# Taking the two halves of a swapped convolution result back on the way out, instead of copying its input across the partitions

## The chip, the cores and the metric

The kernel runs on one core of one Trainium2 chip. The metric is the device time of one execution in microseconds (us); lower is better. The kernel before takes 3551.16 us, the median of 3 runs (3546.42 to 3553.47). The profile is one further execution of 3549.22 us.

## The reference, cut to what matters

The input `x` is float32, 32 images x 384 channels x 64 x 64. Two layers follow each other, and each adds a depthwise convolution of its group-normalised input:

```
def _gn(v, G=32, eps=1e-5):            # groups of 12 channels
    g = v.reshape(B_, G, C_ // G, H_, W_)
    m = jnp.mean(g, axis=(2, 3, 4), keepdims=True)
    s = jnp.var(g, axis=(2, 3, 4), keepdims=True)
    return ((g - m) / jnp.sqrt(s + eps)).reshape(v.shape)

x = x + _L0_conv_ref(_gn(x), L0_conv_offset)   # shift by whole pixels, 3x3 depthwise
x = x + _L1_conv_ref(_gn(x), w77, b77, w53, b53, w35, b35, w7w, w7h, w5w, w5h)
                                               # the sum of these is one 7x7 depthwise, plus a bias
return x
```

## The kernel before

**Tiles.** The 64 rows of a picture lie on 64 partitions, so two channels fill 128: one on the lower half (partitions 0 to 63), one on the upper. A *unit* is one group of 12 channels in 8 images; there are 32 groups x 4 = 128 units, and four units in a row share their weights. A unit is cut into three *duos* of four channels. A duo has two pairs, s = 0 and s = 1, of 512 columns each (8 images x 64 pixels), two channels to a pair. 384 duos in all.

**A convolution on TensorE.** The rows of a picture are the contracted dimension: a 64x64 band matrix holds a column of the kernel, and its horizontal taps are matmuls with the columns moved by one. Numbers are split in fp16 into a high and a low part (`HL0`, `HL1`), and three products are added (high x high, high x low, low x high). One channel only needs a 64x64 quadrant of the array, so `conv` (line 669) issues four matmuls for each tap, one to each quadrant: `tiles` (line 660) lists (pair, row half read, column half written). The first pair goes straight (lower to lower, upper to upper). The second pair has the other two quadrants, lower to upper and upper to lower. So that its result still lands on its own half, its input is copied to the opposite half beforehand: `HS0` and `HS1` are such copies of the second pair of `HL0` and `HL1`. A duo takes 36 matmuls for the first layer (`l0`, into `ps_l0`) and 84 + 4 for the second (`l1`, into `ps_l1_a` and `ps_l1_b` in turn).

**The copies.** SP issues them as DMAs from SBUF to SBUF: `swap0` (line 220) and `swap1` (line 225), each one DMA up and one down, in groups of one or two duos. They wait until GpSimd has written the low part, and TensorE waits for them in `l0` (line 690) and `l1` (line 709).

**The turns.** Every engine has its own program in a fixed order, written out over *turns* t, three to a step s (t = 3s + a). In turn t TensorE does `l0(t)`, then `l1(t - 7)`, and when a = 1 also `sums(s)` (line 667), a small matmul that adds the statistics over the partitions. TensorE takes its instructions in order, so in `sums` it waits for VectorE with everything behind it.

- VectorE in turn t: with a = 2 first `variances(s)`; then `residual(t - 8)` (line 613, adds the scaled result of the second layer to `X`); with a = 2 `shifts(s)`; then `evacuate(t)` (line 606, adds the first layer's result to `X`); then with a = 0 or 1 eight `bn_stats` (line 539), and with a = 1 five small instructions (`row_sums`) that release `sums`. Once in four units it also writes new band matrices (`l0_matrix` line 603, `unfold` line 594).
- ScalarE in step s: `root` (the scale), `norm1` (8 instructions, line 374), then `high1`, `high0` and the eight of `norm0` (fp16 high parts, lines 408 and 393).
- GpSimd: the low parts, `low1` (line 341) and `low0` (line 336), each an instruction of 1024 columns.
- SP: in each turn the store of a finished duo (line 216), the load of the duo nine turns ahead (line 207), and the copies between them.

Of the kernel before, what the change touches and what calls it, by code (L numbers as in the profile page):

```python
# [5 lines left out]
def conv_block_kernel(nc, x, offset, w77, b77, w53, b53, w35, b35, w7w, w7h, w5w, w5h, out):  # L6
# [10 lines left out]
    P = 128  # L17
# [45 lines left out]
    with ctx:  # L63
# [79 lines left out]
        swapped0 = [sem(f"swapped0_{n}") for n in range(2)]  # L143
        swapped1 = [[sem(f"swapped1_{n}{m}") for m in range(2)] for n in range(2)]
# [27 lines left out]
        out_ready = sem("out_ready")  # L172
# [28 lines left out]
        def _(sp):  # L201
# [18 lines left out]
            def swap0(u, group, qs):  # L220
                sp.wait_ge(lo0_ready, u * NQ + qs.stop)
                sp.dma_start(HS0[upper, qs, :, :], HL0[lower, qs, :, 1, :]).then_inc(swapped0[group], 16)  # L222
                sp.dma_start(HS0[lower, qs, :, :], HL0[upper, qs, :, 1, :]).then_inc(swapped0[group], 16)

            def swap1(u, group, qs):
                b = u % 2
                sp.wait_ge(lo1_ready, u * NQ + qs.stop)
                sp.dma_start(HS1[upper, b, qs, :, :], HL1[lower, b, qs, :, 1, :]).then_inc(swapped1[b][group], 16)  # L228
                sp.dma_start(HS1[lower, b, qs, :, :], HL1[upper, b, qs, :, 1, :]).then_inc(swapped1[b][group], 16)

            def load_hankel(n):
                if n >= 2:
                    sp.wait_ge(wt_ready, n - 1)
                for rows, first, step in ((lower, 0, 3), (upper, 1, 1)):
                    sp.dma_start(HK[rows, n % 2, :, 0:ROW],
                                 bass.AP(tensor=hankel_d.tensor, offset=(n * CH + first) * ROWD,
                                         ap=[[1, H], [step * ROWD, 2], [1, ROW]])).then_inc(hankel_loaded[n % 2], 16)
# [80 lines left out]
        def _(pool):  # L318
# [24 lines left out]
            for s in range(-3, NU + 2):  # L343
                if live(s - 1):
                    low1(s - 1, 0)
                if live(s + 1):
                    low0(s + 1, 2)
                if live(s - 1):
                    low1(s - 1, 1)
                    low1(s - 1, 2)  # L350
                if live(s + 2):
                    low0(s + 2, 0)
                    low0(s + 2, 1)

        @block.scalar
        def _(act):
# [54 lines left out]
            for s in range(-2, NU + 2):  # L411
                if live(s + 2) or live(s - 1):
                    root(s)
                if live(s - 1):
                    norm1(s - 1)
                    high1(s - 1, 0)
                if live(s + 1):
                    high0(s + 1, 2)
                if live(s - 1):
                    high1(s - 1, 1)  # L420
                    high1(s - 1, 2)
                if live(s + 2):
# [5 lines left out]
        def _(dve):  # L428
# [177 lines left out]
            def evacuate(d):  # L606
                u, q = duo(d)
                dve.wait_ge(l0_done, d + 1)
                dve.scalar_tensor_tensor(xduo(u, q), ps_l0[:, :, :].rearrange("p s n -> p (s n)"),  # L609
                                         1.0 / (ACT_SCALE * L0_SCALE), xduo(u, q), ALU.mult, ALU.add)\  # L610
                    .then_inc(x1_ready, 1)

            def residual(d):
# [4 lines left out]
                for s in range(2):  # L618
                    v = xduo(u, q)[:, s * PIX:(s + 1) * PIX]
                    n = (u // NO) * NPAIR + 2 * q + s  # L620
                    ins = dve.scalar_tensor_tensor(v, ps_l1[d % 2][:, s, :], SCALE[:, n:n + 1], v, ALU.mult, ALU.add)  # L621
                ins.then_inc(out_ready, 1)
# [36 lines left out]
        def _(pe):  # L659
# [9 lines left out]
            def conv(d, ps, taps, passes, done):  # L669
# [3 lines left out]
                for t in range(len(passes) * taps):  # L673
                    plain, crossed, weight = passes[t // taps]
                    j = (reach, *(n for n in range(taps) if n != reach))[t % taps]
                    x0, x1 = max(0, reach - j), min(W, W + reach - j)
                    for s, r, to in tiles:
                        rows, cols = slice(r * H, (r + 1) * H), slice(to * H, (to + 1) * H)
                        v = (plain, crossed)[s][rows, :].rearrange("p (i x) -> p i x", i=NI)
# [6 lines left out]
            def l0(d):  # L686
# [3 lines left out]
                pe.wait_ge(swapped0[q // 2], 32 * (u + 1))  # L690
# [8 lines left out]
                h, l = ((HL0[:, q, n, 0, :], HS0[:, q, n, :]) for n in range(2))  # L699
                conv(d, ps_l0, T0, ((*h, high), (*h, low), (*l, high)), l0_done)  # L700

            def l1(d):
# [15 lines left out]
                h, l = ((HL1[:, b, q, n, 0, :], HS1[:, b, q, n, :]) for n in range(2))  # L718
# [38 lines left out]
```

## Time and profile before

| | |
|---|---|
| median of 3 runs | 3551.16 us |
| profiled execution | 3549.22 us, of which the span from the first to the last instruction is 3547.4 us |
| TensorE matmul busy | 2806.3 us (79%) |
| VectorE busy | 2334.2 us (66%) |
| ScalarE busy | 2048.2 us (58%) |
| GpSimd busy | 1628.2 us (46%) |
| DMA queue of the kernel | 666.22 MB, 86.9% of 16 engines |
| mean granted TensorE clock | 0.940 |

Times in the trace count from the first instruction. PE is TensorE, DVE is VectorE, ACT is ScalarE, POOL is GpSimd, and SPq is the queue of SP. No engine is busy all the time, so the share of busy time alone doesn't say what bounds the kernel; the waits and the order of the turns do. The trace leaves the digit out of names such as `HS0`, `HL1` or `ps_l0`: both copies read `HS<-HL`.

### The profile page before, as it was taken

How to read it: one execution, taken by the hardware profiler on the slowest of the kernel's cores; microseconds unless marked ns; L12 is line 12 of the kernel's file. 1: busy time of each engine (PE TensorE's matmuls, PEld its weight loads, DVE VectorE, ACT ScalarE, POOL GpSimd, SP SyncE). 2: the span in 40 equal slices, each digit the busy share in tenths (PEclk: the TensorE clock that was granted, in tenths of full speed). 3: DMA queues.
4: the chain of work that ended last, by engine and by line, in shares of the span. 5: the costliest groups of instructions: out<-in, count | busy, mean ns of one | idle time of the engine just before them, and what ended most of it. 6: DMA issues, size and time to landing. Idle time of an engine off the chain costs nothing.

```text
span 3547.4 us, 111383 instructions
## 1 busy us (share of the span) xinstructions
PE 2806.3 (79%) x47878; PEld 1696.0 (48%) x47878; DVE 2334.2 (66%) x5012; ACT 2048.2 (58%) x2951; POOL 1628.2 (46%) x777
## 2 busy tenths in 40 slices
PE   1677887887887878787788877887877888778888
PEld 0344454444554445454445444454544444445555
DVE  5666676666676666766666666666666666666774
ACT  2555655665655556665566555656655665556563
POOL 2444544444544444454445444544444444445443
PEclk9899999999999999999999999999999999999999
DMA  6798898999998888998989888999899888899985
GB/s 125 150 201 187 184 202 196 194 200 197 195 205 186 193 185 195 207 197 189 200 196 195 184 190 191 195 199 202 194 194 195 192 191 187 183 197 195 203 193 130
DMA packets 1918908, 673.35 MB, mean 190 GB/s; under 512 B 1696626, under 2 KB 1893458, under 8 KB 1918418
## 3 DMA queue, kind: packets, MB, share of 16 engines
q1 hardware_dynamic: 1918418, 666.22, 86.9%
q8 instruction: 380, 6.23, 0.7%
q14 instruction: 110, 0.90, 0.1%
HBM read 262.39 MB, written 202.33 MB: 131 GB/s over the span
## 4 chain that ended last, share of the span: by engine, by line
PE 29%; SPq 22%; DVE 18%; DMA 15%; ACT 6%; POOL 6%; issue 4%; DVEq 0%; POOLq 0%; ACTq 0%
DMA HS<-HL 14%; PE ps_l_a L681 10%; PE ps_l_b L681 10%; DVE BN L539 9%; SPq L207 8%; PE ps_l L681 7%; ACT N L374 5%; SPq L216 4%; SPq L228 4%; POOL HL L341 4%; DVE X L621 3%; POOL HL L336 2%; SPq L222 2%; DVE X L609 2%; ACT HL L408 1%
## 5 line engine op out<-in xcount | busy, mean ns | idle before, releaser
L374 ACT ACTIVATE N<-X,COEF 128x384 f32<-128x384 f32 x2048 | 1253.2, 694 | 347.7 <-POOL HL L336 200.0
L341 POOL TENSOR_TENSOR HL<-N,HL 128x1024 f16<-128x1024 f32 x384 | 815.7, 2139 | 1362.7 <-ACT HL L408 1362.7
L681 PE MATMUL ps_l_a<-HL,WT 64*64 64x488 f16 (+3 forms) x8064 | 972.3, 397 | 250.0 <-DMA HS<-HL 249.2
L681 PE MATMUL ps_l_b<-HL,WT 64*64 64x488 f16 (+3 forms) x8064 | 964.2, 394 | 224.4 <-DMA HS<-HL 223.7
L336 POOL TENSOR_TENSOR HL<-N,HL 128x1024 f16<-128x1024 f16 x384 | 816.9, 2134 | 535.0 <-ACT HL L393 508.5
L681 PE MATMUL ps_l_a<-HS,WT 64*64 64x488 f16 (+3 forms) x8064 | 969.6, 397 | 0.0
L539 DVE BATCH_NORM_STATS2 BN<-X 128x6 f32<-128x384 f32 x2048 | 964.7, 544 | 0.1
L681 PE MATMUL ps_l_b<-HS,WT 64*64 64x488 f16 (+3 forms) x8064 | 962.0, 395 | 0.0
L681 PE MATMUL ps_l<-HL,MY 64*64 64x504 f16 (+1 forms) x6912 | 826.1, 380 | 40.2 <-DVE X L609 21.2
L681 PEld LDWEIGHTS ps_l_a<-HL,WT 64*64 64x64 f16 x8064 | 557.3, 113 | 620.6 <-issue 354.4
L681 PEld LDWEIGHTS ps_l_b<-HL,WT 64*64 64x64 f16 x8064 | 556.4, 113 | 592.9 <-issue 332.0
L681 PE MATMUL ps_l<-HS,MY 64*64 64x504 f16 (+1 forms) x6912 | 820.8, 380 | 0.2 <-issue 0.2
L621 DVE SCALAR_TENSOR_TENSOR X<-ps_l_a,SCALE,X 128x512 f32<-128x512 f32 x384 | 264.0, 729 | 486.5 <-PE ps_l_a L722 486.5
L681 PEld LDWEIGHTS ps_l<-HL,MY 64*64 64x64 f16 x6912 | 423.4, 108 | 317.9 <-issue 52.9
L609 DVE SCALAR_TENSOR_TENSOR X<-ps_l,X 128x1024 f32<-128x1024 f32 x384 | 469.8, 1223 | 146.2 <-PE ps_l L681 126.1
L393 ACT ACTIVATE HL<-N 128x1024 f16 x384 | 397.8, 1049 | 275.7 <-PE ps_l L681 241.9
L621 DVE SCALAR_TENSOR_TENSOR X<-ps_l_b,SCALE,X 128x512 f32<-128x512 f32 x384 | 264.0, 729 | 444.6 <-PE ps_l_b L722 444.6
L368 ACT ACTIVATE COEF<-RS 128x16 f32<-128x16 f32 (+1 forms) x131 | 28.2, 216 | 839.3 <-DVE RS L578 822.2
L681 PEld LDWEIGHTS ps_l_a<-HS,WT 64*64 64x64 f16 x8064 | 462.2, 114 | 3.4
L681 PEld LDWEIGHTS ps_l_b<-HS,WT 64*64 64x64 f16 x8064 | 459.2, 113 | 0.0
L408 ACT ACTIVATE HL<-N 128x1024 f16<-128x1024 f32 x384 | 389.4, 1046 | 4.1
L681 PEld LDWEIGHTS ps_l<-HS,MY 64*64 64x64 f16 x6912 | 370.5, 108 | 2.5 <-issue 1.0
(84 smaller groups left out, 773.0 us busy)
## 6 DMA issues: line engine op xcount, KB each, us to landing
X<-in_x_dram SPq DMA_DIRECT2D x768, 256.0 KB, 4.8
out_dram<-X SPq DMA_DIRECT2D x768, 256.0 KB, 4.3
HS<-HL SPq DMA_DIRECT2D x512, 256.0 KB, 5.4
HS<-HL SPq DMA_DIRECT2D x512, 128.0 KB, 3.8
HK<-hankel_scratch SPq DMA_DIRECT2D x192, 261.0 KB, 5.4
HM<-shift_scratch SPq DMA_DIRECT2D x64, 144.0 KB, 4.3
hankel_scratch<-N SPq DMA_DIRECT2D x1, 830.2 KB, 4.2
shift_scratch<-MHL SPq DMA_DIRECT2D x1, 144.0 KB, 7.9
```

The source lines that it names most:

```text
L207: sp.dma_start(xduo(u, q)[:, s * PIX:(s + 1) * PIX].rearrange("p (i x) -> p i x", i=NI), x_v[u % NO, (u // NO) * NPAIR + 2 * q + s]).then_ ...
L216: sp.dma_start(out_v[u % NO, (u // NO) * NPAIR + 2 * q + s], xduo(u, q)[:, s * PIX:(s + 1) * PIX].rearrange("p (i x) -> p i x", i=NI))\
L228: sp.dma_start(HS1[upper, b, qs, :, :], HL1[lower, b, qs, :, 1, :]).then_inc(swapped1[b][group], 16)
L336: pool.tensor_tensor(l, v[:, :, 0:W], h, ALU.subtract).then_inc(lo0_ready, 1)
L341: pool.tensor_tensor(l, N1[:, q * DUO:(q + 1) * DUO], h, ALU.subtract).then_inc(lo1_ready, 1)
L374: ins = act.activation(dst[:, :, i, :], src[:, :, i, :], IDENT, scale=COEF[:, s % 2, 0, n:n + 1], bias=COEF[:, s % 2, 1, n:n + 1])
L393: act.activation(HL0[:, q, 0, :, :].rearrange("p s (i x) -> p (s i) x", x=W), v[:, :, 0:W], IDENT)\
L408: act.activation(HL1[:, u % 2, q, 0, :, :].rearrange("p s n -> p (s n)"), N1[:, q * DUO:(q + 1) * DUO], IDENT).then_inc(h1_ready, 1)
L539: ins = dve.bn_stats(BN[:, kind, i, :], src[:, :, i, :])
L609: dve.scalar_tensor_tensor(xduo(u, q), ps_l0[:, :, :].rearrange("p s n -> p (s n)"), 1.0 / (ACT_SCALE * L0_SCALE), xduo(u, q), ALU.mult, A ...
L621: ins = dve.scalar_tensor_tensor(v, ps_l1[d % 2][:, s, :], SCALE[:, n:n + 1], v, ALU.mult, ALU.add)
L681: ins = pe.matmul(o[:, :, x0:x1], weight(s, j)[rows, :], v[:, :, x0 + j - reach:x1 + j - reach], start=(t == 0), stop=(done is not None an ...
```

## The change

The copies `HS0` and `HS1` with their DMAs, semaphores and waits are gone. TensorE reads the second pair from `HL0` and `HL1` where it lies, so its result lands on the opposite half of PSUM, and whoever takes it out writes it to the right half:

- First layer: `evacuate` is three VectorE instructions in place of one, the first pair on 128 partitions, then the two halves of the second pair, each from the opposite half of PSUM.
- Second layer: `residual` on VectorE keeps the first pair alone. The second pair is done by a new `second` on ScalarE (two instructions of 64 partitions, scaled, into a new float32 tile `Z` with two places) and a new `add` on GpSimd (one instruction, `Z` onto `X`).
- SP stores the first pair when VectorE has added it, the second when GpSimd has. `l1` waits until both `residual` and `second` have emptied the PSUM tile that it fills.
- The weights of the second layer are loaded so that each band matrix lies on the half where its channel now is (`load_hankel`).

```
-            def swap0(u, group, qs): ...      # both with their DMAs and calls
-            def swap1(u, group, qs): ...
...
@@ store
+                    sp.wait_ge(out_ready[s], d + 1)
...
@@ gpsimd
+            def add(d):
+                u, q = duo(d)
+                v = xduo(u, q)[:, PIX:DUO]
+                pool.wait_ge(z_ready, d + 1)
+                pool.tensor_tensor(v, Z[:, d % 2, :], v, ALU.add).then_inc(out_ready[1], 1)
...
@@ scalar
+            def second(d):
...
+                act.wait_ge(conv_done, d + 1)
+                if d > 1:
+                    act.wait_ge(out_ready[1], d - 1)
+                n = (u // NO) * NPAIR + 2 * q + 1
+                for to, rows in ((lower, upper), (upper, lower)):
+                    ins = act.activation(Z[to, d % 2, :], ps_l1[d % 2][rows, 1, :], IDENT, scale=SCALE[to, n:n + 1])
+                ins.then_inc(z_ready, 1)
...
@@ vector, evacuate
-                dve.scalar_tensor_tensor(xduo(u, q), ps_l0[:, :, :].rearrange("p s n -> p (s n)"),
-                                         1.0 / (ACT_SCALE * L0_SCALE), xduo(u, q), ALU.mult, ALU.add)\
-                    .then_inc(x1_ready, 1)
+                v = xduo(u, q)
+                for to, rows, s in ((slice(0, P), slice(0, P), 0), (lower, upper, 1), (upper, lower, 1)):
+                    cols = slice(s * PIX, (s + 1) * PIX)
+                    ins = dve.scalar_tensor_tensor(v[to, cols], ps_l0[rows, s, :], 1.0 / (ACT_SCALE * L0_SCALE),
+                                                   v[to, cols], ALU.mult, ALU.add)
+                ins.then_inc(x1_ready, 1)
@@ vector, residual
-                for s in range(2):
-                    v = xduo(u, q)[:, s * PIX:(s + 1) * PIX]
...
+                v = xduo(u, q)[:, 0:PIX]
+                n = (u // NO) * NPAIR + 2 * q
+                dve.scalar_tensor_tensor(v, ps_l1[d % 2][:, 0, :], SCALE[:, n:n + 1], v, ALU.mult, ALU.add)\
+                    .then_inc(out_ready[0], 1)
...
@@ tensor, l0 and l1
-                pe.wait_ge(swapped0[q // 2], 32 * (u + 1))
-                pe.wait_ge(swapped1[b][(q + 1) // 2], 32 * (u // 2 + 1))
-                    pe.wait_ge(out_ready, d - 1)
+                    pe.wait_ge(out_ready[0], d - 1)
+                    pe.wait_ge(z_ready, d - 1)
-                h, l = ((HL1[:, b, q, n, 0, :], HS1[:, b, q, n, :]) for n in range(2))
+                h, l = ((HL1[:, b, q, n, 0, :], HL1[:, b, q, n, 1, :]) for n in range(2))
```

The order on VectorE, before: the turns a = 0 and a = 1 of a unit, up to the last small instruction of `row_sums`.

```order
L621 SCALAR_TENSOR_TENSOR X<-ps_l_b,SCALE,X 128x512 x2
L609 SCALAR_TENSOR_TENSOR X<-ps_l,X 128x1024
L539 BN_STATS BN<-X 128x6 x8
L621 SCALAR_TENSOR_TENSOR X<-ps_l_a,SCALE,X 128x512 x2
L609 SCALAR_TENSOR_TENSOR X<-ps_l,X 128x1024
L539 BN_STATS BN<-X 128x6 x8
L563 TENSOR_SCALAR ps_mom<-BN 128x16x2
```

The same place on VectorE after the change (line 628 is `residual`, 617 `evacuate`, 544 the statistics).

```order
L628 SCALAR_TENSOR_TENSOR X<-ps_l_b,SCALE,X 128x512
L617 SCALAR_TENSOR_TENSOR X<-ps_l,X 128x512
L617 SCALAR_TENSOR_TENSOR X<-ps_l,X 64x512 x2
L544 BN_STATS BN<-X 128x6 x8
L628 SCALAR_TENSOR_TENSOR X<-ps_l_a,SCALE,X 128x512
L617 SCALAR_TENSOR_TENSOR X<-ps_l,X 128x512
L617 SCALAR_TENSOR_TENSOR X<-ps_l,X 64x512 x2
L544 BN_STATS BN<-X 128x6 x8
```

Each turn has one instruction of `residual` less and two of `evacuate` more, ahead of the statistics. On ScalarE, before, one step from `root` to the next `root`:

```order
L368 ACTIVATE COEF<-RS 128x16
L374 ACTIVATE N1<-X,COEF 128x6x64 x8
L408 ACTIVATE HL1<-N1 128x1024
L393 ACTIVATE HL0<-N0 128x1024
L408 ACTIVATE HL1<-N1 128x1024 x2
L374 ACTIVATE N0<-X,COEF 128x6x64 x8
L393 ACTIVATE HL0<-N0 128x1024 x2
```

The same step on ScalarE after (line 407 is `second`, 355 `root`, 361 `norm1` and `norm0`, 395 `high1`, 380 `high0`).

```order
L407 ACTIVATE Z<-ps_l1_a,SCALE 64x512 x2
L355 ACTIVATE COEF<-RS 128x16
L361 ACTIVATE N1<-X,COEF 128x6x64 x8
L395 ACTIVATE HL1<-N1 128x1024
L407 ACTIVATE Z<-ps_l1_b,SCALE 64x512 x2
L380 ACTIVATE HL0<-N0 128x1024
L395 ACTIVATE HL1<-N1 128x1024 x2
L407 ACTIVATE Z<-ps_l1_a,SCALE 64x512 x2
L361 ACTIVATE N0<-X,COEF 128x6x64 x8
L380 ACTIVATE HL0<-N0 128x1024 x2
```

A `second` stands ahead of `root`, after the first `high1`, and ahead of `norm0`: six instructions more in a step. GpSimd gets an `add` (line 322) ahead of the first `low1`, ahead of the first `low0`, and after the third `low1`.

## Rows read from the trace of the kernel before

**Rows 1.** The page: chain by engine, DMA packets, the kernel's queue, the copies' issues.
```profile
PE 29%; SPq 22%; DVE 18%; DMA 15%; ACT 6%; POOL 6%; issue 4%; DVEq 0%; POOLq 0%; ACTq 0%
...
DMA packets 1918908, 673.35 MB, mean 190 GB/s; under 512 B 1696626, under 2 KB 1893458, under 8 KB 1918418
...
q1 hardware_dynamic: 1918418, 666.22, 86.9%
...
HS<-HL SPq DMA_DIRECT2D x512, 256.0 KB, 5.4
HS<-HL SPq DMA_DIRECT2D x512, 128.0 KB, 3.8
```

**Rows 2.** Waits: who waited for whom, us in total, times, longest.
```profile
PE ps_l_a L681 <- DMA HS<-HL: 249.2, 68, 7.9
...
PE ps_l_b L681 <- DMA HS<-HL: 223.7, 87, 5.5
PE ps_sum L667 <- DVE SUMS L567: 220.5, 109, 26.5
```

**Rows 3.** Windows of two units: length, busy per engine, PEclk, DMA share, GB/s.
```profile
1038.38:1062.77 24.39, 20.77 (x378) 13.17 (x378) 16.94 (x36) 15.91 (x23) 12.66 (x6) 1.00 1.04 216
1062.77:1094.30 31.53, 23.59 (x390) 13.32 (x392) 20.24 (x43) 16.02 (x23) 12.67 (x6) 0.89 0.84 181
```

**Rows 4.** Timeline of TensorE: start, us, instruction, idle before it.
```profile
1047.52 0.41 PE L681 MATMUL ps_l<-HL,MY 64*64 64x512 f16 x2
...
1054.14 0.41 PE L681 MATMUL ps_l<-HL,MY 64*64 64x512 f16 x2
...
1062.33 0.41 PE L667 MATMUL ps_sum<-SUMS,PAR 128*128 128x32 f32 x2 [0.89 <-DVE SUMS L567]
1062.67 0.40 PE L681 MATMUL ps_l<-HL,MY 64*64 64x512 f16 x2
```

**Rows 5.** Timeline of VectorE, the same unit.
```profile
1054.54 1.39 DVE L621 SCALAR_TENSOR_TENSOR X<-ps_l_a,SCALE,X 128x512 f32<-128x512 f32 x2
1056.33 1.23 DVE L609 SCALAR_TENSOR_TENSOR X<-ps_l,X 128x1024 f32<-128x1024 f32 x1 [0.40 <-PE ps_l L681]
1057.47 3.77 DVE L539 BATCH_NORM_STATS2 BN<-X 128x6 f32<-128x384 f32 x8
1061.27 0.20 DVE L563 TENSOR_SCALAR ps_mom<-BN 128x32 f32<-128x32 f32 x1
```

**Rows 6.** Timeline of VectorE, a unit with new band matrices.
```profile
1084.78 1.20 DVE L594 COPY WT<-HK 128x960 f16<-128x960 f16 x2
1085.90 1.40 DVE L621 SCALAR_TENSOR_TENSOR X<-ps_l_b,SCALE,X 128x512 f32<-128x512 f32 x2
```

**Rows 7.** Line 603: durations min/median/max in ns.
```profile
L603 DVE TENSOR_SCALAR MY<-HM,MASK x96: 301/310/2124, 48.1 to 3400.7; 128x384 f16<-128x384 f16 x96
```

**Rows 8.** Clock after an idle stretch: TensorE's timeline.
```profile
695.02 0.41 PE L667 MATMUL ps_sum<-SUMS,PAR 128*128 128x32 f32 x2 [2.40 <-DVE SUMS L567]
```

**Rows 9.** Window just behind it, columns as in Rows 3.
```profile
695.40:704.10 8.70, 8.43 (x129) 4.33 (x132) 3.96 (x11) 6.14 (x11) 0.20 (x1) 0.80 1.06 225
```

**Rows 10.** Groups by form: count, busy us, mean ns, idle before.
```profile
L374 ACT ACTIVATE N<-X,COEF 128x384 f32<-128x384 f32 x2048 | 1253.2, 694 | 347.7 <-POOL HL L336 200.0 <-DVEq L586 147.7
...
L341 POOL TENSOR_TENSOR HL<-N,HL 128x1024 f16<-128x1024 f32 x384 | 815.7, 2139 | 1362.7 <-ACT HL L408 1362.7
...
L393 ACT ACTIVATE HL<-N 128x1024 f16 x384 | 397.8, 1049 | 275.7 <-PE ps_l L681 241.9 <-issue 16.2 <-ACT N L374 14.8
```

**Rows 11.** Timeline of ScalarE: `norm1` and `norm0` of one step.
```profile
1065.29 4.89 ACT L374 ACTIVATE N<-X,COEF 128x384 f32<-128x384 f32 x8 [1.16 <-DVEq L586]
...
1075.65 4.90 ACT L374 ACTIVATE N<-X,COEF 128x384 f32<-128x384 f32 x8 [1.54 <-POOL HL L336]
```

**Rows 12.** Line 667, one pair of matmuls a unit: min/median/max ns, first and last start.
```profile
L667 PE MATMUL ps_sum<-SUMS,PAR x262: 262/297/420, 20.1 to 3511.5; 128*128 128x32 f32 x125, 128*128 128x16 f32 x6
```

**Rows 13.** Window of the start, columns as in Rows 3.
```profile
27.50:134.70 107.20, 33.31 (x432) 17.12 (x436) 58.71 (x160) 39.55 (x58) 29.52 (x14) 0.84 0.65 131
```

More of the change, by code:

```diff
@@ L142, in conv_block_kernel @@
         hankel_loaded = [sem(f"hankel_loaded{n}") for n in range(2)]
-        swapped0 = [sem(f"swapped0_{n}") for n in range(2)]
-        swapped1 = [[sem(f"swapped1_{n}{m}") for m in range(2)] for n in range(2)]
         index_ready = sem("index_ready")
@@ L171, in conv_block_kernel @@
         conv_done = sem("conv_done")
-        out_ready = sem("out_ready")
+        z_ready = sem("z_ready")
+        out_ready = [sem(f"out_ready{n}") for n in range(2)]
         START = -LOAD
@@ L218, in store @@
                         .then_inc(stored[q], 16)
[L220 to L229, printed above, removed]
             def load_hankel(n):
@@ L233, in load_hankel @@
                     sp.wait_ge(wt_ready, n - 1)
-                for rows, first, step in ((lower, 0, 3), (upper, 1, 1)):
+                for rows, first in ((lower, 0), (upper, 1)):
                     sp.dma_start(HK[rows, n % 2, :, 0:ROW],
                                  bass.AP(tensor=hankel_d.tensor, offset=(n * CH + first) * ROWD,
-                                         ap=[[1, H], [step * ROWD, 2], [1, ROW]])).then_inc(hankel_loaded[n % 2], 16)
+                                         ap=[[1, H], [2 * ROWD, 2], [1, ROW]])).then_inc(hankel_loaded[n % 2], 16)
             def load_shifts(g):
@@ L341, in low1 @@
                 pool.tensor_tensor(l, N1[:, q * DUO:(q + 1) * DUO], h, ALU.subtract).then_inc(lo1_ready, 1)
-            for s in range(-3, NU + 2):
+            def add(d):
[3 more added lines that the diff above has]
+                pool.tensor_tensor(v, Z[:, d % 2, :], v, ALU.add).then_inc(out_ready[1], 1)
+            for s in range(-3, NU + 3):
+                if there(3 * s - 6):
+                    add(3 * s - 6)
                 if live(s - 1):
                     low1(s - 1, 0)
+                if there(3 * s - 5):
+                    add(3 * s - 5)
                 if live(s + 1):
@@ L350, in _ @@
                     low1(s - 1, 2)
+                if there(3 * s - 4):
+                    add(3 * s - 4)
                 if live(s + 2):
@@ L409, in high1 @@
                                IDENT).then_inc(h1_ready, 1)
-            for s in range(-2, NU + 2):
+            def second(d):
+                u, q = duo(d)
+                if d == 0:
+                    act.wait_ge(scale_loaded, 32)
+                act.wait_ge(conv_done, d + 1)
[5 more added lines that the diff above has]
+                ins.then_inc(z_ready, 1)
+            for s in range(-2, NU + 3):
+                if there(3 * s - 6):
+                    second(3 * s - 6)
                 if live(s + 2) or live(s - 1):
@@ L416, in _ @@
                     high1(s - 1, 0)
+                if there(3 * s - 5):
+                    second(3 * s - 5)
                 if live(s + 1):
@@ L421, in _ @@
                     high1(s - 1, 2)
+                if there(3 * s - 4):
+                    second(3 * s - 4)
                 if live(s + 2):
@@ L673, in conv @@
                 for t in range(len(passes) * taps):
-                    plain, crossed, weight = passes[t // taps]
+                    first, second, weight = passes[t // taps]
                     j = (reach, *(n for n in range(taps) if n != reach))[t % taps]
@@ L678, in conv @@
                         rows, cols = slice(r * H, (r + 1) * H), slice(to * H, (to + 1) * H)
-                        v = (plain, crossed)[s][rows, :].rearrange("p (i x) -> p i x", i=NI)
+                        v = (first, second)[s][rows, :].rearrange("p (i x) -> p i x", i=NI)
                         o = ps[cols, s, :].rearrange("p (i x) -> p i x", i=NI)
@@ L698, in low @@
                     return MY[:, q, 2 * j + 1, :]
-                h, l = ((HL0[:, q, n, 0, :], HS0[:, q, n, :]) for n in range(2))
+                h, l = ((HL0[:, q, n, 0, :], HL0[:, q, n, 1, :]) for n in range(2))
                 conv(d, ps_l0, T0, ((*h, high), (*h, low), (*l, high)), l0_done)
```

19 lines of the change are left out of this document (1 added, 18 removed).

## The prediction

> **What bounds the kernel now.** I read the chain on the page first, then the waits, then two units in windows and timelines. In the chain [rows 1] the reader should see that SP's queue (22%) and the DMAs (15%) hold more of it than TensorE (29%), though they compute nothing. The waits [rows 2] say where this touches TensorE: 249.2 + 223.7 = 472.9 us for the copies `HS`, and 220.5 us in `sums` for VectorE's statistics. Nothing else of size makes TensorE wait.
>
> One unit shows the pattern. A turn without a wait takes 1054.14 - 1047.52 = 6.62 us on TensorE [rows 4], so three take 19.86. The unit in that window lasted 24.39 us, the next one 31.53, at a granted clock of 0.89 [rows 3]. In the first, the turn a = 1 starts at 1054.14 and `sums` only at 1062.33, 8.19 us later, with 0.34 more until the next turn starts [rows 4]. So 13.24 + 8.19 + 0.34 = 21.77 us are explained, and the other 2.62 are the copies. In the 31.53 us unit they are more: late copies leave TensorE idle, and then the clock falls.
>
> Where the 8.19 comes from is to be seen on VectorE [rows 5]: `evacuate` starts at 1056.33, 2.19 us into the turn, since the first layer's matmuls are only then done; the statistics start 1.14 later, the small sums at 1061.27, another 3.80 on, and TensorE has them at 1062.33, 1.06 on: 2.19 + 1.14 + 3.80 + 1.06 = 8.19. TensorE goes in order, so this stretch of VectorE is a part of the period in each unit. It's longer than the 6.62 of matmuls beside it, so whatever the change adds to it comes out in full.
>
> **The change part by part.**
>
> *The copies go.* 1024 DMAs, 512 x 256 KB and 512 x 128 KB [rows 1], and TensorE's 472.9 us of waiting for them. What is late next? After `sums`, `l0` has its low part from a step earlier; the `l1` that had to wait there is the second duo of a unit whose first duo has already run, and its low part was written by GpSimd a unit ago, since what held it was SP's queue and not GpSimd. So I put nothing in this place, and a unit without any trouble is left with the 21.77 and what VectorE adds.
>
> *`evacuate` is three pieces of 512 columns.* 1024 columns cost 1.14 us to the next instruction; two of 512 in `residual` last 1.39 together [rows 5]. A piece is therefore between 1.14 / 2 = 0.57 and 1.39 / 2 = 0.70, if the crossing halves and 64 partitions cost nothing of their own (no row shows an instruction that crosses; the other end is a rival below). I take 0.61: 1.83 in place of 1.14, +0.69 us; range +0.57 to +0.96. All of it lies in the stretch above and nothing hides it: 8.19 becomes 8.88.
>
> *`residual` has one piece in place of two*, -0.61 to -0.70. In the turn a = 1 VectorE idled 0.40 us before `evacuate` [rows 5]. The turn before it now has 0.69 more, this one 0.66 less: 0.37 are left, so the loss isn't doubled. Normal unit: 13.24 + 8.88 + 0.34 = 22.46 us.
>
> *New matrices, once in four units.* `unfold` costs 1085.90 - 1084.78 = 1.12 us [rows 6] in a turn a = 0, of which 0.37 are covered: +0.75, or 0.19 a unit. `l0_matrix` mostly lasts 310 ns, within the cover, but up to 2124 [rows 7]. GpSimd, which gets more to do, is what I suspect behind the long ones: up to 2.12 - 0.37 = 1.75 once in four units, 0 to 0.44 a unit. I take 0.10.
>
> The Trainium skill has a rule on this ("GPSIMD Engine Reference", 8. Key points): GpSimd shares its SBUF interfaces with VectorE and contends with VectorE instructions in a two-port mode or with two SBUF inputs. The spread of line 603 fits it, that of the row of `unfold` doesn't need it. `evacuate` and `residual` have one input in PSUM, so by this rule the new `add` leaves them alone, and only the 0 to 0.44 above are touched.
>
> *The clock.* `sums` now ends an idle stretch of 8.88 - 6.62 = 2.3 us, or 3.0 in the unit with `unfold`. Before, one of 2.40 us at the same place [rows 8] was followed by a window with a clock of 0.80 [rows 9], a loss of 0.20 x 8.70 = 1.74 us; at 0.89 us [rows 4] none followed until the longer wait behind it. So each unit may lose 0 to 1.74. I take one fall in seven units, 0.25 a unit: the longer gap in about every second group.
>
> *ScalarE's `second`, GpSimd's `add`.* An instruction of 384 columns takes 694 ns, one of 1024 1049 [rows 10]; in between, 512 columns take 0.69 to 1.05, by the line through both 0.77. PSUM as a source isn't in these rows. Three times two pieces: 4.6 us (4.1 to 6.3) on the 15.91 that a unit has [rows 3], 20.5 in 22.46. The waits in its order: the 1.16 ahead of `norm1` [rows 11] was mostly VectorE's `residual`, and halves; the 1.54 ahead of `norm0` [rows 11], for GpSimd, is where a `second` (1.5) now stands, though `add` delays GpSimd there by half of 2139 ns [rows 10], 1.07. That leaves about 0.6 + 20.5 = 21.1, under 22.46, and GpSimd at 12.66 + 3.2 = 15.9. The new waits in `l1` are for a tile emptied a whole turn or more before. Behind `second` on ScalarE stand `root` and `norm0`; the first is released by VectorE 1.5 us after `sums`, when a `second` that TensorE released before `sums` is done. From `sums` to the first low part of `low1` it's then about 2.2 + 4.9 + 1.0 + 2.1 = 10.2 us, and TensorE reads it 15.5 us after `sums`. Value taken: 0.
>
> The Trainium skill speaks against this part ("ScalarE: Activation LUTs", Rules for kernel authors): add and mul belong on VectorE, not ScalarE. By it the second half of `residual` would stay on VectorE; by the rows that costs 0.66 with 0.37 of cover left, 0.3 us a unit in the very stretch that TensorE waits for, some 37 us in all. So here the rows go against the rule, as ScalarE has the room.
>
> *SP and the DMA engines.* SP waits in `store` for GpSimd's `add` and holds the next load behind it. The add comes up to 6 us after `residual` did; but loads run nine turns ahead, two more than the statistics need, 13 us, so it's hidden. What would uncover it is a rival.
>
> **The sum.** 22.46 + 0.19 + 0.10 + 0.25 = 23.0 us a unit. `sums` runs 131 times between 20.1 and 3511.5 [rows 12]; the start up to 134.7 [rows 13] is first loads and weight tables, and I take 5 us off for the copies: 129.7. Then 126 periods, before (3511.5 - 134.7) / 126 = 26.8 on average, now 23.0: 2898. The tail, 3547.4 - 3511.5 = 35.9, loses a copy and wins a `second`: 32. Span 3060 us. The profiled execution had 1.8 us besides its span and lay 1.9 us below the median, so the metric is **3063 us**, 13.7% faster. Its own range, from 22.2 to 24.0 us a unit, is 2960 to 3190.
>
> **The rivals.**
>
> A. *The clock falls in every unit* (or nearly). For it: a single 2.40 us gap was enough once. Against: the page's waits hold many gaps of this place, 220.5 us in 109, 2.0 on average, with a mean clock still at 0.94. Each unit 1.74 in place of 0.25: 24.5 us, 3063 + 126 x 1.49 = 3250 us.
>
> B. *ScalarE becomes the bound.* If reading PSUM makes a piece 1.5 us, ScalarE has 15.9 + 9.0 + 0.6 = 25.5 a unit: 3063 + 126 x 2.5 = 3380 us. For it: only 1.4 us of room. Against: it needs more than the row of double the columns shows (1.05).
>
> C. *Loads become late.* The engines have been full (share 1.04 in a 24.39 us unit [rows 3]). Without the copies' 196.6 MB the share falls by bytes to 86.9 x 0.70 = 61% of the old span, 17.0 us a unit; by packets (the 196832 between 512 B and 2 KB [rows 1] are the copies) to 86.9 x 0.90 = 78%, 21.6 us a unit. Even that is under 23.0, but then with 6% to spare, and loads behind GpSimd's late `add` would show at `bn_stats`. I give it 24.5 us a unit, 3250.
>
> D. *The wait was hidden anyway.* TensorE would wait at the same place for the low part instead, and only the 5.4 us of landing [rows 1] would shrink to what GpSimd needs. Against: the part is a unit old. Half of 472.9 stays: 3300 us.
>
> E. *Slower: crossing halves is dear.* One mechanism, in `evacuate`: each of its two crossing pieces takes p. With both turns a = 0 and a = 1 filled by it, `sums` stands 4.85 + 2 x (0.61 + 2p) after the turn's start, the unit is 13.24 + 0.34 + that + 0.54 for matrices and clock. It equals the 26.8 of before at about p = 1.65 us; with p = 1.9 it's 27.8, about 3670 us. No row has such an instruction, for or against; its neighbours of 512 columns take 0.7.
>
> **Chances.** Forecast 0.70, A 0.09, B 0.06, C 0.08, D 0.04, E 0.03. The range is 2960 to 3250: it holds the forecast's own range but for a little at either end, and A and C in half of their cases. Runs of this kernel tell 0.2%, 7 us, from no change. Only E and a sliver of others end slower or at no change: faster 0.96, same 0.01, slower 0.03.
>
> **What would show it.** In the profile after: no `HS` rows; a turn still 6.62; `sums` 8.8 to 8.9 us after its turn's start, TensorE's wait there 220 growing to about 300 us, and no wait of TensorE between `l0` and `l1`; three pieces of `evacuate` 0.6 apart; `second`'s pieces under 0.8 us and the wait of `root` for VectorE still there, if short; clock near 0.98. It's wrong if TensorE waits for `z_ready`, for `low1` or for loads by way of `bn_stats`, if pieces that cross are longer than those that don't, or if units without new matrices take over 24 us.

## The result and the profile after

The changed kernel takes 3355.01 us, the median of 4 runs (3344.3 to 3355.44), against 3552.31 us for the kernel before: ratio 0.945, 95% interval 0.942 to 0.949. So it's 5.5% faster. The forecast was 3063 us and a range of 2960 to 3250; the time lies above it. The profiled execution took 3355 us with a span of 3353.4.

The page after, the lines that answer to [rows 1] and to the table of before, busy time first:

```profile
PE 2908.9 (87%) x47878; PEld 1497.0 (45%) x47878; DVE 2477.8 (74%) x5396; ACT 2579.0 (77%) x3719; POOL 2102.0 (63%) x1161
...
PEclk8889988898988899888989888998889898889989
...
q1 hardware_dynamic: 1705426, 464.83, 63.4%
...
PE 57%; DVE 40%; issue 2%; DMA 1%; SPq 0%; ACT 0%; POOL 0%; POOLq 0%; DVEq 0%; ACTq 0%
```

SP and the DMAs have left the chain: it now runs through TensorE and VectorE alone. But TensorE's matmuls are busy for 2908.9 us where it was 2806.3 before, for the same 47878 matmuls, and the granted clock is 0.899 in place of 0.940. That is the first thing to see here: matmuls that take longer, with no more of them. The trace's clock record has two levels, full (2.4 GHz) and half (1.2 GHz); a share such as 0.93 is the mean over a window, and a *fall* is a stretch at half clock.

The waits after, for [rows 2]:

```profile
PE ps_sum L674 <- DVE SUMS L572: 425.8, 128, 27.7
...
PE ps_l L688 <- DVE X L617: 11.5, 5, 2.3
...
PE ps_l_b L688 <- POOL HL L316: 0.7, 1, 0.7
```

The 472.9 us for the copies are gone and nothing has taken their place. The wait for the statistics nearly doubled, from 220.5. Where it stands, on TensorE's timeline (start, us, instruction, idle before it), the turn a = 1 of a unit without new matrices and the `sums` of the three units ahead of it:

```profile
1011.27 0.41 PE L674 MATMUL ps_sum<-SUMS,PAR 128*128 128x32 f32 x2 [2.38 <-DVE SUMS L572]
...
1036.68 0.64 PE L674 MATMUL ps_sum<-SUMS,PAR 128*128 128x32 f32 x2 [3.33 <-DVE SUMS L572]
...
1063.38 0.42 PE L674 MATMUL ps_sum<-SUMS,PAR 128*128 128x32 f32 x1 [3.52 <-DVE SUMS L572]
...
1080.07 0.38 PE L688 MATMUL ps_l<-HL,MY 64*64 64x512 f16 x4
...
1089.23 0.41 PE L674 MATMUL ps_sum<-SUMS,PAR 128*128 128x32 f32 x2 [2.38 <-DVE SUMS L572]
...
1089.57 0.41 PE L688 MATMUL ps_l<-HL,MY 64*64 64x512 f16 x4
```

From the turn's start to `sums` it's 1089.23 - 1080.07 = 9.16 us (8.19 before [rows 4], 8.88 forecast). VectorE in the same unit, for [rows 5]:

```profile
1081.44 0.73 DVE L628 SCALAR_TENSOR_TENSOR X<-ps_l_b,SCALE,X 128x512 f32<-128x512 f32 x1
1082.24 2.10 DVE L617 SCALAR_TENSOR_TENSOR X<-ps_l,X 128x512 f32<-128x512 f32 x3
1084.37 3.78 DVE L544 BATCH_NORM_STATS2 BN<-X 128x6 f32<-128x384 f32 x8
1088.18 0.20 DVE L568 TENSOR_SCALAR ps_mom<-BN 128x32 f32<-128x32 f32 x1
```

The three pieces take 1084.37 - 1082.24 = 2.13 us to the next instruction where one took 1.14: +0.99. The rest of the stretch is as before. And four units in a row, `sums` to `sums`, with the columns of [rows 3]:

```profile
1011.27:1036.68 25.41, 22.07 (x375) 11.71 (x375) 19.98 (x44) 20.91 (x31) 17.30 (x11) 0.91 0.67 147
1036.68:1063.38 26.70, 23.18 (x375) 11.65 (x375) 19.91 (x43) 19.77 (x29) 15.22 (x9) 0.88 0.55 120
1063.38:1089.23 25.85, 23.48 (x374) 11.72 (x374) 18.88 (x41) 19.67 (x29) 16.62 (x10) 0.88 0.57 125
1089.23:1113.67 24.44, 22.07 (x374) 11.88 (x374) 17.68 (x39) 20.11 (x30) 16.33 (x10) 0.93 0.82 186
```

A plain unit, the last one, takes 24.44 us where 13.24 + 9.16 + 0.34 = 22.74 are to be explained by work and wait at full clock; the missing 1.70 are the 0.07 of its clock, 0.07 x 24.44 = 1.7. No full unit has a clock of 1.00 any more: behind each of the 62 stretches of 2.38 us and the 61 longer ones ahead of `sums` the record falls.

The new work is where it was thought: ScalarE's two pieces take 683 ns each, GpSimd's add 1280 ns (forecast 1070), and TensorE waits for neither.

```profile
L322 POOL TENSOR_TENSOR X<-Z,X 128x512 f32<-128x512 f32 x384 | 491.6, 1280 | 44.1 <-ACT Z L407 44.0
L407 ACT ACTIVATE Z<-ps_l_a,SCALE 64x512 f32<-64x512 f32 x384 | 262.3, 683 | 214.6 <-PE ps_l_a L728 210.6
```

### The profile page after: what moved, and what is told of

It is laid out like the page before. It is cut to its first block, busy times and chain, and to the rows that moved or that the text cites. A ratio compares the mean times of both kernels' runs of the same rounds, so it can differ in the third digit from the quotient of the medians.

```text
span 3353.4 us, 111894 instructions
## 1 busy us (share of the span) xinstructions
PE 2908.9 (87%) x47878; PEld 1497.0 (45%) x47878; DVE 2477.8 (74%) x5396; ACT 2579.0 (77%) x3719; POOL 2102.0 (63%) x1161
## 3 DMA queue, kind: packets, MB, share of 16 engines
q1 hardware_dynamic: 1705426, 464.83, 63.4%
## 4 chain that ended last, share of the span: by engine, by line
PE 57%; DVE 40%; issue 2%; DMA 1%; SPq 0%; ACT 0%; POOL 0%; POOLq 0%; DVEq 0%; ACTq 0%
PE ps_l L688 26%; DVE BN L544 21%; PE ps_l_b L688 14%; PE ps_l_a L688 14%; DVE X L617 12%; PE ps_sum L674 2%; DVE X L628 1%; DVE MY L608 1%; DVE WT L599 1%; DVE ps_mom L568 1%; DVE ps_mom L570 1%; DVE ps_mom L569 1%; PE ps_l_a L728 1%; PE ps_l_b L728 1%; DVE SUMS L572 1%
## 5 line engine op out<-in xcount | busy, mean ns | idle before, releaser
L617 DVE SCALAR_TENSOR_TENSOR X<-ps_l,X 64x512 f32<-64x512 f32 (+1 forms) x1152 | 793.4, 689 | 409.4 <-PE ps_l L688 395.2
L688 PE MATMUL ps_l<-HL,MY 64*64 64x504 f16 (+1 forms) x13824 | 1035.2, 453 | 12.2 <-DVE X L617 11.5
L688 PEld LDWEIGHTS ps_l_b<-HL,WT 64*64 64x64 f16 x16128 | 479.0, 111 | 436.5 <-issue 66.3
L688 PEld LDWEIGHTS ps_l_a<-HL,WT 64*64 64x64 f16 x16128 | 476.2, 111 | 432.6 <-issue 63.5
L322 POOL TENSOR_TENSOR X<-Z,X 128x512 f32<-128x512 f32 x384 | 491.6, 1280 | 44.1 <-ACT Z L407 44.0
L407 ACT ACTIVATE Z<-ps_l_a,SCALE 64x512 f32<-64x512 f32 x384 | 262.3, 683 | 214.6 <-PE ps_l_a L728 210.6
L407 ACT ACTIVATE Z<-ps_l_b,SCALE 64x512 f32<-64x512 f32 x384 | 262.3, 683 | 209.4 <-PE ps_l_b L728 205.4
L628 DVE SCALAR_TENSOR_TENSOR X<-ps_l_b,SCALE,X 128x512 f32<-128x512 f32 x192 | 137.6, 717 | 205.8 <-PE ps_l_b L728 205.8
L628 DVE SCALAR_TENSOR_TENSOR X<-ps_l_a,SCALE,X 128x512 f32<-128x512 f32 x192 | 137.4, 716 | 150.4 <-PE ps_l_a L728 150.4
L599 DVE COPY WT<-HK 128x960 f16<-128x960 f16 x192 | 115.6, 644 | 1.0
```

Of the source, the lines that this page charges most:

```text
L322: pool.tensor_tensor(v, Z[:, d % 2, :], v, ALU.add).then_inc(out_ready[1], 1)
L407: ins = act.activation(Z[to, d % 2, :], ps_l1[d % 2][rows, 1, :], IDENT, scale=SCALE[to, n:n + 1])
L617: ins = dve.scalar_tensor_tensor(v[to, cols], ps_l0[rows, s, :], 1.0 / (ACT_SCALE * L0_SCALE), v[to, cols], ALU.mult, ALU.add)
L628: dve.scalar_tensor_tensor(v, ps_l1[d % 2][:, 0, :], SCALE[:, n:n + 1], v, ALU.mult, ALU.add)\
L688: ins = pe.matmul(o[:, :, x0:x1], weight(s, j)[rows, :], v[:, :, x0 + j - reach:x1 + j - reach], start=(t == 0), stop=(done is not None an ...
```

## The experiments

The theory after the result: TensorE's clock falls in every unit behind the longer idle stretch, and this, with somewhat more than forecast for the pieces and the new matrices, is the whole miss. The rival: the longer VectorE work is all of it, and the clock costs little. All ratios are to the kernel before on the same chip (3542 us in the first two groups of runs, 3537 in the last).

### Filling the idle stretch

```
+            def fill(n):
+                for _ in range(n):
+                    pe.matmul(ps_fill[:, 32:512], ONES[:, 0:P], ONES[:, 0:480], start=True, stop=True)
...
                 if a == 1 and (live(s + 2) or live(s - 1)):
+                    if there(t) and there(t - LAG):
+                        fill(10)
                     sums(s)
```

The filler writes an unused part of the PSUM bank that holds the statistics, so in the rows `ps_sum` bears the name `ps_fill`.

> The changed kernel with ten extra full-array matmuls of 480 columns (about 0.2 us each, 2.0 us together, into an unused part of a PSUM bank) on TensorE just ahead of the small statistics matmul in each full unit. They compute nothing that is used, and they end before VectorE's statistics arrive, so only the clock can change. Theory (the clock falls in every unit because TensorE is idle for 2.4 to 3.5 us ahead of the statistics, and this is what the forecast missed): clock back to about 1.0 in units with the short gap, a turn start to turn start of 22.7 us in a plain unit and 23.3 on average, 3355 - 126 x 2.3 = about 3065 us. Rival (VectorE's longer stretch and the new matrices are the whole loss, the clock costs nothing beside them): no change, 3355 us, or slower by what the filler adds.

Measured: 3081.11 us, ratio 0.870 (0.867 to 0.873), clock 0.996. Ten matmuls more in each unit made the kernel 274 us faster, 274 / 126 = 2.2 us a unit. Its timeline on TensorE, a plain unit, and then four units in windows:

```profile
1023.83 2.20 PE L679 MATMUL ps_fill<-ONES 128*128 128x480 bf16 x10
1026.26 0.41 PE L675 MATMUL ps_fill<-SUMS,PAR 128*128 128x32 f32 x2 [0.24 <-DVE SUMS L573]
```

```profile
1003.50:1026.26 22.76, 22.52 (x384) 12.01 (x385) 17.69 (x39) 20.11 (x30) 16.34 (x10) 1.00 0.93 203
1026.26:1049.98 23.72, 22.52 (x385) 11.99 (x385) 19.98 (x44) 20.91 (x31) 17.33 (x11) 1.00 0.76 167
1049.98:1074.11 24.13, 22.52 (x384) 11.99 (x385) 20.15 (x43) 19.98 (x29) 15.48 (x9) 1.00 0.60 131
1074.11:1096.88 22.77, 22.52 (x385) 12.02 (x385) 18.62 (x41) 19.58 (x29) 16.32 (x10) 1.00 0.59 130
```

`sums` still waits for VectorE, now by 0.24 us, so the filler delays nothing; the clock is 1.00, a plain unit 22.77 us, the 22.74 of the sum above. The theory is shown, the rival has fallen: the clock alone was 8% of the changed kernel's time.

### A smaller filler

> The changed kernel with three filling matmuls (0.6 us) ahead of the statistics matmul, in place of the ten of the first filler run. The idle stretch that is left is about 1.8 us in the two plain units of four and 2.7 to 2.9 in the two with new matrices. Theory (the clock falls by the length of one idle stretch, and 2.3 us is about where it begins: 1.4 us never, 2.27 in about half, 2.37 always): no fall in plain units, one in each of the others, two plain units 22.7, the others 23.8 + 1.7 = 25.5, mean 24.1: 3081 + 126 x 0.75 = about 3175 us, clock 0.95. Rival (any missing work at this place lets it fall): every unit still falls, about 3340 us.

The edit is `fill(3)` in place of `fill(10)`. Measured: 3203.7 us (0.904, 0.901 to 0.908), clock 0.952. The time is within 1% of the forecast's 3175, but not in the way it says:

```profile
1018.41 0.41 PE L675 MATMUL ps_fill<-SUMS,PAR 128*128 128x32 f32 x2 [3.03 <-DVE SUMS L573]
1041.17 0.41 PE L675 MATMUL ps_fill<-SUMS,PAR 128*128 128x32 f32 x2 [1.65 <-DVE SUMS L573]
```

The plain stretches are 1.65 us; behind 31 of 62 of them the clock record falls, which the theory excluded. And behind 13 of the 14 stretches of 3.0 us it does not; the unit behind the one above is this window (columns of [rows 3]):

```profile
1018.41:1041.17 22.76, 21.10 (x378) 11.33 (x378) 18.63 (x41) 19.60 (x29) 16.31 (x10) 1.00 0.59 130
```

So the length of this stretch alone doesn't decide. What else does stays open; that the time came out near the forecast is luck.

### One piece in `evacuate`

```
-                for to, rows, s in (...):          # three pieces
...
+                dve.scalar_tensor_tensor(xduo(u, q), ps_l0[:, :, :].rearrange("p s n -> p (s n)"),
+                                         1.0 / (ACT_SCALE * L0_SCALE), xduo(u, q), ALU.mult, ALU.add)\
+                    .then_inc(x1_ready, 1)
```

> The changed kernel with the first layer's result taken back in one instruction of 1024 columns in place of three pieces, so the second pair of the first layer is added to the wrong half (the result differs there). This gives back what the pieces added to the stretch that TensorE waits for, 2.13 - 1.14 = 1.0 us. Theory (pieces lengthen the stretch by 1.0 and with it the idle gap from 1.4 to 2.4 us, and it is the gap's length that makes the clock fall): gap 1.4 us, no fall in plain units, a plain unit 21.75 us, about 22.2 to 22.5 on average, 2930 to 2980 us. Rival (the clock falls here whatever the gap is, because TensorE has nothing else to do): 3355 - 126 x 1.0 = 3230 us with the clock still near 0.90.

Measured: 2876.44 us, ratio 0.812 (0.809 to 0.815), clock 0.996. Below even the theory's 2930. TensorE's timeline, two units in a row:

```profile
1022.22 0.41 PE L671 MATMUL ps_sum<-SUMS,PAR 128*128 128x32 f32 x2 [1.38 <-DVE SUMS L572]
...
1043.97 0.41 PE L671 MATMUL ps_sum<-SUMS,PAR 128*128 128x32 f32 x2 [1.37 <-DVE SUMS L572]
```

A plain unit is 21.75 us, exactly as summed, and a stretch of 1.38 lets the clock be; all 123 of them are alike, also those with new matrices, since what `unfold` and `l0_matrix` cost is covered again. The price of two pieces more is thus 3355 - 2876 = 479 us: 274 by the clock (from the filler run), and 205, 1.6 a unit, by VectorE, of which 1.0 is the pieces and the rest the lost cover.

### Three pieces that don't cross

```
-                for to, rows, s in ((slice(0, P), slice(0, P), 0), (lower, upper, 1), (upper, lower, 1)):
+                for to, rows, s in ((slice(0, P), slice(0, P), 0), (lower, lower, 1), (upper, upper, 1)):
```

> The changed kernel with the three pieces kept, but each half of the second pair written to its own half (the second pair of the first layer goes to the wrong channel; the result differs there). It tells crossing from the number of pieces. Theory (pieces that cross start only when the one before is done: 0.705 us apart in the trace, against 0.58 to 0.66 for straight ones): pieces 0.58 to 0.66 apart, stretch shorter by 0.15 to 0.35 us, gap 2.05 to 2.2 us, 3300 to 3340 us with the clock still falling in most units. Rival (crossing costs nothing, the number of pieces is all): pieces 0.705 apart as before, 3355 us.

Measured: 3253.46 us, ratio 0.918 (0.915 to 0.921), clock 0.93. More than the 15 to 55 us expected. VectorE, a plain turn a = 0:

```profile
1023.06 1.99 DVE L617 SCALAR_TENSOR_TENSOR X<-ps_l,X 128x512 f32<-128x512 f32 x3 [1.19 <-PE ps_l L688]
1025.08 3.78 DVE L544 BATCH_NORM_STATS2 BN<-X 128x6 f32<-128x384 f32 x8
```

Three straight pieces take 2.02 us, crossing ones 2.13: crossing costs 0.05 us each, far from the rival with 1.65 and more. But the idle stretch falls with it from 2.38 to 2.27 us, and that is enough to keep the clock in part of the units. Two units, `sums` on TensorE, and the windows behind them (the columns of [rows 9]):

```profile
1061.96 0.41 PE L674 MATMUL ps_sum<-SUMS,PAR 128*128 128x32 f32 x2 [2.27 <-DVE SUMS L572]
...
1084.61 0.41 PE L674 MATMUL ps_sum<-SUMS,PAR 128*128 128x32 f32 x2 [2.26 <-DVE SUMS L572]
```

```profile
1062.30:1071.00 8.70, 8.70 (x165) 4.83 (x168) 4.36 (x11) 7.45 (x13) 4.43 (x4) 1.00 0.80 193
1085.00:1093.70 8.70, 8.70 (x133) 4.44 (x136) 5.02 (x13) 6.89 (x12) 4.41 (x4) 0.80 0.65 143
```

The same stretch of 2.27 us once leaves the clock at 1.00 and once brings 0.80; so it went in 27 and 35 of the 62 plain units. At 2.38 us, in the changed kernel, it fell in all 62. So 0.11 us of VectorE a unit went with 102 us, of which 0.11 x 126 = 14 are its own and the rest goes with the clock (0.930 against 0.899).

### The statistics matmul a little later

```
                 if there(t):
                     l0(t)
+                if a == 2 and (live(s + 2) or live(s - 1)):
+                    sums(s)
                 if there(t - LAG):
                     l1(t - LAG)
-                if a == 1 and (live(s + 2) or live(s - 1)):
-                    sums(s)
```

> The changed kernel with the small statistics matmul issued behind the first layer's matmuls of the next turn in place of ahead of them. Nothing else is moved. Theory (TensorE's in-order wait for VectorE is both the idle stretch and the cause of the slow clock; 2.0 us of work put ahead of the wait leaves 0.4 to 1.5 us of idle): gap 0.4 us in plain units, clock 1.0, unit 20.6 to 21.5 us, 2780 to 2900 us. Rival (the statistics then come too late for ScalarE's chain, which was almost as long as the unit): TensorE waits for low1 or z_ready, units of 23 us or more, 3050 us or more.

Measured: 2829.85 us, ratio 0.799 (0.796 to 0.802), clock 0.993. This is the fastest version here, 16% below the changed kernel and 20% below the one before, with the same work. TensorE:

```profile
1032.77 0.41 PE L674 MATMUL ps_sum<-SUMS,PAR 128*128 128x32 f32 x2 [0.42 <-DVE SUMS L572]
...
1054.54 0.41 PE L674 MATMUL ps_sum<-SUMS,PAR 128*128 128x32 f32 x2 [1.39 <-DVE SUMS L572]
```

Some 2.0 us of matmuls that depend on nothing late now stand ahead of the wait; 0.42 us are left of 2.38, and the clock stays up. The chain through ScalarE has the room: TensorE's waits for the low parts come to 3.7 us in the whole run.

### Later still

`sums` behind the first of the three products of `l1(t - LAG)` in that turn.

> The changed kernel with the statistics matmul still later: behind the first of the three products (28 matmuls, 1.5 us) of the second layer in the same turn. In the run of 2830 us TensorE still idled 0.4 us in two units of four and 1.0 to 1.6 in the others ahead of it. Theory (what is left there is only this idle time, 0.4 + 0.4 + 1.4 + 1.4 in four units, and ScalarE, busy for 91% of that run, has room for it): units of 20.2 to 20.6 us, 2740 to 2790 us. Rival (ScalarE is the bound by then: 19.7 us of work a unit and its waits for VectorE's shifts): no gain, 2810 to 2860 us, with TensorE waiting for low1, low0 or z_ready instead.

Measured: 2856.19 us, ratio 0.808 (0.805 to 0.810): 26 us slower than the version before it. The theory fell. The time lies in the rival's range, but its waits are the smaller part. The main waits of this kernel:

```profile
PE ps_l L690 <- DVE X L617: 121.9, 105, 4.3
DVE MOM L579 <- PE ps_sum L674: 118.8, 98, 6.9
```

VectorE waits for `sums` ahead of `residual` and `evacuate`; with `sums` later it waits 118.8 us (51.2 in the version before), `evacuate` ends late, and TensorE waits for it in the next turn's `l0` (121.9 us, 19.8 before). Of what the rival named there are 23.7 us of waiting for `low0`, and ScalarE holds 14% of the chain that ended last, where it held 0%; no run here parts the two causes. TensorE and VectorE wait for each other, and the best place for `sums` is between too early for the one and too late for the other.

### All of the second layer's result on VectorE

The filler of ten, without `second` and `add`; `residual` in three pieces as `evacuate`.

> The changed kernel with the ten filling matmuls (so that the clock stays up) and with all of the second layer's result taken back by VectorE in three pieces: no second on ScalarE, no add on GpSimd. To be held against the filler run with ScalarE and GpSimd, 3081 us. Forecast's estimate (0.3 us a unit, one straight piece more with 0.37 us of cover): 3081 + 37 = about 3120 us. Estimate from the new trace (two crossing pieces, 1.41 us more on VectorE in the turn with the statistics, of which only some 0.14 us is covered): +1.3 us a unit in plain units and more where new matrices stand, 3081 + 126 x 1.3 = about 3245 us or more, clock perhaps falling again as the filler no longer fills the gap. Rival (ScalarE and GpSimd, at 84% and 68%, are a limit of their own and VectorE isn't): under 3081 us.

Measured: 3501.73 us, ratio 0.988 (0.985 to 0.992), against 3081.11 with ScalarE and GpSimd: 421 us more, 3.3 a unit. Both estimates were too low, the prediction's 37 us by a factor of ten: it counted one straight piece, and a second pair that crosses takes two. VectorE (start, us, the turns a = 0 and a = 1 of a plain unit), and TensorE behind the filler:

```profile
1009.05 2.28 DVE L601 SCALAR_TENSOR_TENSOR X<-ps_l_a,SCALE,X 128x512 f32<-128x512 f32 x3 [3.15 <-PE ps_l_a L705]
1011.36 2.09 DVE L588 SCALAR_TENSOR_TENSOR X<-ps_l,X 128x512 f32<-128x512 f32 x3
1013.49 3.78 DVE L515 BATCH_NORM_STATS2 BN<-X 128x6 f32<-128x384 f32 x8
1017.18 2.26 DVE L601 SCALAR_TENSOR_TENSOR X<-ps_l_b,SCALE,X 128x512 f32<-128x512 f32 x3
1019.48 2.09 DVE L588 SCALAR_TENSOR_TENSOR X<-ps_l,X 128x512 f32<-128x512 f32 x3
1021.61 3.78 DVE L515 BATCH_NORM_STATS2 BN<-X 128x6 f32<-128x384 f32 x8
```

```profile
1026.47 0.41 PE L648 MATMUL ps_fill<-SUMS,PAR 128*128 128x32 f32 x2 [2.11 <-DVE SUMS L543]
```

VectorE has no gap left over both turns. The extra work, 1.51 us to the next instruction, enters twice, in the turn a = 0 and again in a = 1, less the 1.19 us that VectorE idled ahead of `evacuate` in a = 0: 1.8 us. So 2.11 us of idle are back behind the filler where there were 0.24. The rest of the 3.3 us lies in the units with new matrices and in the clock, 0.943 in place of 0.996. So ScalarE's and GpSimd's part of the change is worth 421 us here, with the filler in. The Trainium skill's rule of add and mul on VectorE ("ScalarE: Activation LUTs", Rules for kernel authors), followed here, costs 14% of the time.

### Parts of the change put on the kernel before

Two runs keep the copies: one with `sums` moved as in the fastest version, one with `evacuate` in three straight pieces.

> The kernel before, copies kept, with the statistics matmul behind the next turn's first-layer matmuls as in the run of 2830 us. Theory (with the copies in place, SP's queue and the copies' landing set the end of the wait, and the statistics' wait just in front only moves it): -0 to -60 us, 3490 to 3550 us, with the wait for HS grown by about what the wait for the statistics lost. Rival (the in-order wait for the statistics was as good a target before the change as after): -1.4 us x 126 = -180 us, 3370 us.

> The kernel before, copies kept, with the first layer's result taken back in three straight pieces (first pair on 128 partitions, then the second pair's two halves, each on its own half) in place of one instruction. It tells what the pieces cost where the copies still bound the kernel. Theory (much of the 0.8 to 0.9 us a unit is hidden, since TensorE waits for late copies right behind the statistics anyway): 3550 to 3600 us. Rival (the pieces cost as much as behind the change, in full and with a fall of the clock in each unit): 3550 + 126 x 2.5 = about 3870 us.

Measured: `sums` later 3625.26 us, ratio 1.023 (1.019 to 1.028); three pieces 3579.05 us, ratio 1.011 (1.007 to 1.015). The move that gains 525 us behind the change loses 83 ahead of it. Its waits, and those of the pieces:

```profile
PE ps_l_b L681 <- DMA HS<-HL: 317.2, 67, 6.9
PE ps_l_a L681 <- DMA HS<-HL: 308.5, 67, 7.4
```

```profile
PE ps_sum L670 <- DVE SUMS L567: 430.4, 126, 27.1
...
PE ps_l_a L684 <- DMA HS<-HL: 134.0, 38, 6.4
...
PE ps_l_b L684 <- DMA HS<-HL: 51.6, 47, 4.0
```

With `sums` moved, the waits for the statistics and for the copies, 220.5 and 472.9 [rows 2], become 51.5 and 625.7: the idle time is joined into one stretch per unit (5 us in the median), and the clock goes from 0.940 to 0.887. The sum of the waits hardly changes, 693.4 to 677.2 us, so what the move loses seems to be the clock; no run here shows it apart. With the pieces they become 430.4 and 185.6: of VectorE's 0.9 us a unit only 36 / 126 = 0.3 come out, since the rest is hidden in the time in which TensorE would have waited for copies. The two waits are one behind the other, and only what is late last counts.

## Why the prediction was wrong

**The copies.** Right. 1024 DMAs and 472.9 us of waiting went, and nothing took their place. The low parts of `low1` were written 7 to 19 us before TensorE's `l1` began with their duo, by its place in the unit: early enough, though less than the unit that the prediction named. Rival D has fallen, rival C too: DMA is 63.4% of the shorter span, which is 59.9% of the old one, beside the 61% by bytes and far from the 78% by packets.

**The pieces.** The mechanism was right, the size too small: +0.99 us, not +0.69, just over the upper bound of 0.96. I took a time between one instruction of 1024 columns and a pair of 512, but the pieces start 0.71 apart, hardly before the one ahead is done. 0.30 x 126 = 38 us.

**The new matrices.** Taken at 0.29 us a unit. By the filler run the plain units are 22.77 and the mean of four is 23.35, so they cost 0.58: 37 us. `unfold` came out in full, as the cover of 0.37 was gone with longer pieces (0.07 are left: 1082.24 - 1081.44 - 0.73 in VectorE's rows above), and `l0_matrix` is now slow as a rule, not by exception. Line 603 of before, here 608:

```profile
L608 DVE TENSOR_SCALAR MY<-HM,MASK x96: 315/1111/1712, 49.3 to 3220.6; 128x384 f16<-128x384 f16 x96
```

Its median rose from 310 to 1111 ns [rows 7] with GpSimd busy for 63% in place of 46%. The traces tell when it is slow. After the change 62 of the 96 run beside a GpSimd instruction and take 929 to 1712 ns; the 34 that run beside none take 315 to 321. Before, 81 run beside none and take 301 to 320. And in the run without `add`, GpSimd is busy for 46% again and the median is 320. So the long ones are those that meet GpSimd's work, as the prediction suspected. That agrees with the Trainium skill's rule of shared interfaces ("GPSIMD Engine Reference", 8. Key points), and that the pieces with one input in PSUM weren't touched agrees too.

**The clock. This is the step that failed.** It was taken as "one fall in seven units, 0.25 a unit"; it fell in every unit, and in those with new matrices for twice as long (a loss of 0.12 x 26.7 = 3.2 us in one, 1.7 in a plain one). The filler run gives 2.2 us a unit, 274 us, where the forecast had 31. The three terms miss 38 + 37 + 243 = 318 us. Some 22 come back: the start took 118.6 us in place of 129.7, the last three units 58.7 in place of 69, the tail 1 less. That leaves 296; the miss was 292. Two of the prediction's own signs say the same: a plain unit over 24 us, and a clock far from 0.98. With the clock held up the kernel takes 3081 us, 0.6% from the forecast of 3063, but that is partly luck: without its 31 us for the clock the forecast is 3032.

What misled me was the kernel before. I had its own `sums` gaps of 2.0 us on average as evidence against rival A. But the page's 220.5 us in 109 contain one wait of 26.5, and in 53 units, the most common case, the gap was 1.4, far from 2.4. Behind the one row of 2.40 us that I had, it did fall, but more rows of that length would not have helped: of the six gaps of 2.2 to 2.6 us that this trace has in full units, only that one brought a fall before TensorE's next wait. Another of them, and the window behind it, as in [rows 8] and [rows 9]:

```profile
1124.33 0.41 PE L667 MATMUL ps_sum<-SUMS,PAR 128*128 128x32 f32 x2 [2.57 <-DVE SUMS L567]
...
1124.67:1133.37 8.70, 6.99 (x129) 4.31 (x132) 3.74 (x10) 6.26 (x11) 0.01 (x1) 1.00 1.09 229
```

So one in six there, and all 62 behind the change. That idle time ahead of `sums` brings the falls is shown by the filler; why a stretch of this length brings one so much more often after the change is not shown, and stays open. Rival A (0.09) is what happened, and its price of 3250 us was low by its 1.74 in the units with new matrices and by the pieces.

**ScalarE, GpSimd, SP.** Right at 0. ScalarE was at 20.1 us a unit (forecast 20.5), a piece 683 ns where I took 770, so PSUM as a source shows no cost. `add` took 1280 ns in place of 1070, and hid. **Crossing halves** costs 0.05 us a piece; in rival E a piece had to take 1.65 us, and it takes 0.71.

## What to carry to other kernels

Count a TensorE wait by what follows it: in the changed kernel an idle stretch of 2.4 us or more cost itself and then 1.7 to 3.2 us of slow matmuls. Its length alone doesn't tell whether the clock will fall, so give the fall a wide range rather than long odds. When a dominant wait goes, look for the next in-order wait on that engine, and see whether independent work in its queue can be put ahead of it; that move was worth more than the change it followed. But it pays only once the wait behind it is gone, and too late a place makes the partner wait.

## What the runs showed of the hardware

A matmul stream was sped up by useless matmuls: with 1260 more of them the kernel took 274 us less. The idle stretches ahead of `sums` brought the clock down in none of 123 units at 1.38 us (one piece), in 35 of 62 at 2.27 us (straight pieces) and in all 62 at 2.38 us (the changed kernel). But length isn't all: in the kernel before, five of six stretches of 2.2 to 2.6 us brought no fall before the next wait, and with three filling matmuls 31 of 62 stretches of 1.65 us brought one where 13 of 14 of 3.0 us did not. A VectorE instruction of 64 partitions that reads PSUM on one half and writes SBUF on the other took 0.05 us more than a straight one. The 310 ns instructions that build the band matrices took 929 to 1712 ns when GpSimd worked beside them.
